# One gathered table looked up by one-hot products in the first group of a recommendation tower

### What does this kernel compute?

```python
e = stack([tbl_f[ids[:, f]] for f in range(26)], axis=1)          # 2048 x 26 x 128
combined = concatenate([dense[:, None, :], e], axis=1)            # 2048 x 27 x 128
z = einsum('bfd,bgd->bfg', combined, combined)[:, iu, ju]         # 351 pairs
h = maximum(concatenate([z, dense], axis=1) @ W_top1 + b_top1, 0) # 479 -> 512
h = maximum(h @ W_top2 + b_top2, 0)                               # 512 -> 256
y = h @ W_top3
```

### What does the change do?

Table 23 is no longer gathered in the first group: each of that group's two tiles has 15 gathers in place of 16, and its last batch has three. Its 1250 rows are loaded as they are (0.64 MB, as 8 rows and 2 rows for each of 125 partitions) between the fifth and the sixth of the ten resident tables. Its ids are spread over the partitions by one more small product, VectorE makes its one-hots in two instructions between the third and the fourth one-hot, and TensorE multiplies in ten fp32 products after the fifth one-hot product. ScalarE copies the result to `featT`. The places it uses are those of buffers that are written later (`gram`, `x1_high`, `x1_low`). The groups after the first gather table 23 as before.

```diff
+FIRST_TABLE = 23
+FIRST_ROWS = 2
+GATHERED = [N_GATHERED - (1 if q == 0 else 0) for q in range(GROUPS)]
+FIRST_AFTER = 5
-BATCHES = [[min(PER_BANK, N_TABLES - x - i) for i in range(0, N_TABLES - x, PER_BANK)] for x in ONEHOTS]
+BATCHES = [[min(PER_BANK, n - i) for i in range(0, n, PER_BANK)] for n in GATHERED]
...
             for i in range(N_ONEHOT):
+                if i == FIRST_AFTER:
+                    for part, rows, unit in first_parts:
+                        src = tables[FIRST_TABLE][rows, :].rearrange("(p k) d -> p (k d)", k=unit)
+                        for p in (slice(0, LOAD_PARTS), slice(LOAD_PARTS, OH_PARTS)):
+                            sp.dma_start(first_raw[p, part], src[p, :]).then_inc(first_table_loaded, 16)
...
+            def spread_first_ids():
+                nc.tensor.matmul(ps_t[0][:, 0:GCOLS], ident_r[:, N_ONEHOT:].to_broadcast([N_ONEHOT + 1, 128]),
+                                 ids_cast[:, :], start=True, stop=True).then_inc(first_ids_spread, 1)
+
+            def first_table_product():
+                pe.wait_ge(first_table_loaded, 64)
+                pe.wait_ge(first_onehot_made, 2)
+                n = OH_ROWS + FIRST_ROWS
+                for k in range(n):
+                    rows = first_onehot[0:OH_PARTS, k, :] if k < OH_ROWS else first_onehot_end[0:OH_PARTS, k - OH_ROWS, :]
+                    last = nc.tensor.matmul(ps_t[1][:, 0:GCOLS], first_raw[:, k * DIM:(k + 1) * DIM], rows,
+                                            start=(k == 0), stop=(k == n - 1))
+                last.then_inc(first_used, 1)
...
                 pe.wait_ge(gathered[slot], 16 * count)
+                if n == 0:
+                    pe.wait_ge(first_onehot_made, 2)
+                if n == 1:
+                    pe.wait_ge(first_copied, 1)
...
                 for i in range(first, ONEHOTS[q]):
                     onehot_product(q, i)
+                    if q == 0 and i == FIRST_AFTER - 1:
+                        first_table_product()
                     for k in batches_after(q, i):
                         transpose_batch(q, 0, k)
...
-            make_onehots(0, 0, ONEHOT_BUFS + 1)
+            make_onehots(0, 0, ONEHOT_BUFS)
+            dve.wait_ge(first_ids_spread, 1)
+            for place, rows_at in ((first_onehot, row_id), (first_onehot_end, first_id)):
+                shape = [128, rows_at.shape[1], GCOLS]
+                nc.vector.tensor_tensor(
+                    place[:, :, :], ps_t[0][:, 0:GCOLS].unsqueeze(1).to_broadcast(shape),
+                    rows_at[:, :].unsqueeze(2).to_broadcast(shape), ALU.is_equal).then_inc(first_onehot_made, 1)
+            make_onehot(0, ONEHOT_BUFS)
...
+                    if q == 0 and i == FIRST_AFTER:
+                        act.wait_ge(first_used, 1)
+                        nc.scalar.activation(features(SPLIT - 1, 1),
+                                             ps_t[1][:, 0:GCOLS].rearrange("d (f m i) -> d f m i", f=1, i=PER_HALF),
+                                             ACT.Copy).then_inc(first_copied, 1)
```

More of the change, by code:

```diff
@@ L28 @@
 ONEHOT_TABLES = [f for f in range(N_TABLES) if TABLE_ROWS[f] == SMALL][:N_ONEHOT]
-TABLE_ORDER = [f for f in range(N_TABLES) if f not in ONEHOT_TABLES] + ONEHOT_TABLES
+FIRST_TABLE = 23
+FIRST_ROWS = 2
+TABLE_ORDER = [f for f in range(N_TABLES) if f not in ONEHOT_TABLES + [FIRST_TABLE]] + [FIRST_TABLE] + ONEHOT_TABLES
 N_RESIDENT = min(ONEHOTS)
@@ L184, in build, with first @@
         featT = sb("featT", [128, SLOTS * GMM * HALVES, FEATURES, PER_HALF])
+        with ExitStack() as ctx1:
+            def first(name, shape):
+                return ctx1.enter_context(nc.sbuf_tensor(name, shape, fp32))
+            first_raw = first("first_raw", [OH_PARTS, (OH_ROWS + FIRST_ROWS) * DIM])
+            first_onehot_end = first("first_onehot_end", [128, FIRST_ROWS, GCOLS])
         gram = sb("gram", [GRAM_ROWS, SLOTS, PER_HALF, PAIR_G, GMM])
@@ L191, in build @@
         row_id = sb("row_id", [128, OH_ROWS])
-        ident_r = sb("ident_r", [N_ONEHOT, N_ONEHOT], fp32r)
+        first_id_int = sb("first_id_int", [128, FIRST_ROWS], i32)
+        first_id = sb("first_id", [128, FIRST_ROWS])
+        ident_r = sb("ident_r", [N_ONEHOT + 1, N_ONEHOT + 1], fp32r)
         x1 = sb("x1", [128, KT1, GCOLS])
-        with nc.sbuf_tensor("ids_cast", [N_ONEHOT, GCOLS], fp32r) as ids_cast:
+        with nc.sbuf_tensor("first_onehot", [128, OH_ROWS, GCOLS], fp32) as first_onehot:
             pass
@@ L198, in build @@
         x1_low = sb("x1_low", [128, KT1, GCOLS], fp32r)
+        with nc.sbuf_tensor("ids_cast", [N_ONEHOT + 1, GCOLS], fp32r) as ids_cast:
+            pass
         h2 = sb("h2", [128, M2, GCOLS])
@@ L243, in build @@
         table_loaded = [sem(f"table_loaded{i}") for i in range(N_ONEHOT)]
+        first_table_loaded = sem("first_table_loaded")
+        first_ids_spread = sem("first_ids_spread")
+        first_onehot_made = sem("first_onehot_made")
+        first_used = sem("first_used")
+        first_copied = sem("first_copied")
         table_high_made = sem("table_high_made")
@@ L363, in late_weights @@
                     low[:, k, :])
+        first_parts = [(slice(0, OH_ROWS * DIM), slice(0, SMALL), OH_ROWS),
+                       (slice(OH_ROWS * DIM, (OH_ROWS + FIRST_ROWS) * DIM), slice(SMALL, TABLE_ROWS[FIRST_TABLE]), FIRST_ROWS)]
         def group_ids(q, first, last):
@@ L457, in _ @@
                 .then_inc(row_ids_made, 1)
+            pool.iota(first_id_int[:, :], pattern=[[1, FIRST_ROWS]], base=SMALL, channel_multiplier=FIRST_ROWS)\
+                .then_inc(row_ids_made, 1)
             pool.wait_ge(ids_loaded, 16)
@@ L489, in spread_ids @@
                 table = table_of(0, i)
-                nc.tensor.matmul(ps_m[i % 2][:, 0:GCOLS], ident_r[:, table:table + 1].to_broadcast([N_ONEHOT, 128]),
+                nc.tensor.matmul(ps_m[i % 2][:, 0:GCOLS], ident_r[:, table:table + 1].to_broadcast([N_ONEHOT + 1, 128]),
                                  ids_cast[:, :], start=True, stop=True).then_inc(ids_spread, 1)
+            def spread_first_ids():
[10 more added lines that the diff above has]
+                last.then_inc(first_used, 1)
             def onehot_product(q, i):
@@ L688, in _ @@
                 spread_ids(i)
+            spread_first_ids()
             pe.wait_ge(ident_ready, 2)
@@ L824, in _ @@
             nc.vector.tensor_copy(row_id[:, :], row_id_int[:, :]).then_inc(row_ids_cast, 1)
+            dve.wait_ge(row_ids_made, 2)
+            nc.vector.tensor_copy(first_id[:, :], first_id_int[:, :]).then_inc(row_ids_cast, 1)
             nc.vector.memset(x1[96:128, 0:PAIR_KT, :], 1.0).then_inc(setup_done, 1)
@@ L827, in _ @@
             dve.wait_ge(ident_ready, 2)
-            nc.vector.tensor_copy(ident_r[:, :], ident[0:N_ONEHOT, 0:N_ONEHOT]).then_inc(setup_done, 1)
+            nc.vector.tensor_copy(ident_r[:, :], ident[0:N_ONEHOT + 1, 0:N_ONEHOT + 1]).then_inc(setup_done, 1)
             dve.wait_ge(first_ids_loaded, 16)
-            nc.vector.tensor_copy(ids_cast[:, :], ids_by_table[0:N_ONEHOT, 0, :]).then_inc(ids_casted, 1)
-            dve.wait_ge(row_ids_cast, 1)
-            make_onehots(0, 0, ONEHOT_BUFS + 1)
+            nc.vector.tensor_copy(ids_cast[:, :], ids_by_table[0:N_ONEHOT + 1, 0, :]).then_inc(ids_casted, 1)
+            dve.wait_ge(row_ids_cast, 2)
+            make_onehots(0, 0, ONEHOT_BUFS)
[6 more added lines that the diff above has]
+            make_onehot(0, ONEHOT_BUFS)
             for i in range(N_SPLIT):
@@ L913, in _ @@
         def _(act):
-            act.dma_start(ids_by_table[0:N_ONEHOT, 0, :], ids_t[0:1, :].rearrange("o (i s) -> (o i) s", i=N_ONEHOT))\
+            act.dma_start(ids_by_table[0:N_ONEHOT + 1, 0, :],
+                          ids_t[0:1, :].rearrange("o (i s) -> (o i) s", i=N_ONEHOT + 1))\
                 .then_inc(first_ids_loaded, 16)
@@ L1117 @@
     by_table = inputs["ids"].reshape(TILE, GROUPS, SLOTS, N_TABLES).transpose(3, 1, 2, 0)
-    inputs["ids_t"] = by_table[ONEHOT_TABLES].transpose(1, 0, 2, 3).reshape(GROUPS, N_ONEHOT * GCOLS)
+    inputs["ids_t"] = by_table[ONEHOT_TABLES + [FIRST_TABLE]].transpose(1, 0, 2, 3).reshape(GROUPS, -1)
     names = ["dense_t", "ids", "ids_t"] + [f"tbl_{f}" for f in range(N_TABLES)]
```

### What does the profiler show before the change?

How to read it: one execution, slowest core, us unless ns; L and a number is a source line. 1 busy time by engine, 2 the same in 40 slices (tenths; PEclk the granted TensorE clock), 3 DMA queues, 4 the chain that set the end, 5 groups by cost and what they waited for, 6 DMA issues and landing times.

```text
span 350.4 us, 9992 instructions
## 1 busy us (share of the span) xinstructions
PE 324.2 (93%) x4346; PEld 311.2 (89%) x4346; DVE 246.7 (70%) x214; ACT 140.1 (40%) x278; POOL 247.6 (71%) x269
## 2 busy tenths in 40 slices
PE   6968899998999989998999989998999989999577
PEld 5857898988999989988999989998999989999576
DVE  7799979973798557973499547984499636943432
ACT  2578765462423332352414423243413424243312
POOL 5777777777777777777777777777777777777220
PEclk9999999999999999999999999999999999999699
DMA  5999555544446435444355444364354444324110
GB/s 180 239 257 305 201 95 110 141 161 93 90 107 199 101 77 103 134 159 94 72 118 163 135 88 95 98 204 94 71 109 128 164 91 103 97 54 94 34 24 2
DMA packets 59906, 42.78 MB, mean 122 GB/s; under 512 B 47437, under 2 KB 52168, under 8 KB 59863
## 3 DMA queue, kind: packets, MB, share of 16 engines
q1 hardware_dynamic: 50514, 24.99, 27.4%
q0 software_dynamic: 8560, 16.97, 19.9%
q10 hardware_dynamic: 789, 0.18, 0.3%
HBM read 36.72 MB, written 5.20 MB: 120 GB/s over the span
## 4 chain that ended last, share of the span: by engine, by line
PE 44%; POOL 31%; issue 13%; DMA 9%; SPq 2%; ACT 1%; DVE 1%; ACTq 0%; DVEq 0%; POOLq 0%
POOL emb L469 31%; PE ps_p L517 26%; PE gram_banks L559 7%; DMA emb<-in_tbl_dram,ids_all 4%; PE ps_t L533 3%; DMA table_raw<-in_tbl_dram 3%; SPq L385 2%; PE ps_m L592 2%; PE ps_m L590 2%; PE ps_m L591 2%; DMA x<-last_gram 1%; PE gram_banks L570 1%; DVE last_gram L776 1%; ACT featT L935 0%; PE ps_m L490 0%
## 5 line engine op out<-in xcount | busy, mean ns | idle before, releaser
L469 POOL DMA_INDIRECT emb<-in_tbl_dram,ids_all x256 | 243.0, 949 | 79.5 <-issue 73.8
L760 DVE TENSOR_TENSOR onehot_own<-ids_by_table,ps_m 128x2048 fp32r<-128x2048 int32 x49 | 110.3, 2281 | 19.3 <-PE ps_p L517 17.0
L517 PE MATMUL ps_p<-onehot_own,table_high 125*128 125x256 f32 x432 | 105.9, 287 | 4.0 <-issue 1.7
L517 PE MATMUL ps_p<-onehot_own,table_low 125*128 125x256 f32 x432 | 102.9, 279 | 0.0
L517 PEld LDWEIGHTS ps_p<-onehot_own,table_high 125*128 125x128 f32 x432 | 81.2, 188 | 5.6 <-issue 2.3
L517 PEld LDWEIGHTS ps_p<-onehot_own,table_low 125*128 125x128 f32 x432 | 81.3, 188 | 0.0
L935 ACT ACTIVATE featT<-ps_p 128x512 f32<-128x512 f32 x40 | 26.3, 659 | 76.1 <-PE ps_p L517 76.1
L760 DVE TENSOR_TENSOR onehot_shared<-ids_by_table,ps_m 128x2048 fp32r<-128x2048 int32 x21 | 47.9, 2281 | 10.9 <-ACT h L1027 10.9
L559 PEld LDWEIGHTS gram_banks<-featT 128*52 128x52 f32 x1920 | 48.8, 128 | 4.3 <-issue 3.2
L559 PE MATMUL gram_banks<-featT 128*52 128x52 f32 x1920 | 50.6, 213 | 1.5 <-ACT featT L935 0.8
L517 PE MATMUL ps_p<-onehot_shared,table_high 125*128 125x256 f32 x192 | 47.0, 285 | 1.9 <-issue 1.8
(11 more groups left out here) (86 smaller groups left out, 373.6 us busy)
## 6 DMA issues: line engine op xcount, KB each, us to landing
ids_by_table<-in_ids_t_dram SPq DMA_DIRECT2D x7, 896.0 KB
gram_dram<-gram SPq DMA_DIRECT2D x60, 84.5 KB
table_raw<-in_tbl_dram SPq DMA_DIRECT2D x10, 448.0 KB
emb<-in_tbl_dram,ids_all POOLq DMA_INDIRECT x256
ids_by_table<-in_ids_t_dram SPq DMA_DIRECT2D x7, 384.0 KB, 3.8
w_raw<-in_W_top_dram SPq DMA_DIRECT2D x1, 1024.0 KB, 22.8
x<-in_dense_t_dram SPq DMA_DIRECT2D x7, 128.0 KB
x<-gram_dram SPq DMA_DIRECT2D x7, 78.0 KB
```

The source lines that it names most:

```text
L469: pool.indirect_dma_start(out=emb[:, slot, k, :], out_offset=None, in_=tables[GATHERED_TABLES[f]][:, :], in_offset=bass.IndirectOffsetOnAx ...
L517: last = nc.tensor.matmul(onehot_rows(q, i, 1), part[:, table, dims], rows[:, k, :], start=(k == 0 and part is table_high), stop=(k == OH_ ...
L760: nc.vector.tensor_tensor(onehots[onehot_place(q, i)], ids_at.unsqueeze(1).to_broadcast(shape), rows_at.unsqueeze(2).to_broadcast(shape), ...
```

### How fast was the old version?

| | before |
|---|---|
| median of 3 runs | 351.54 us |
| profiled execution, its time | 352.23 us |
| profiled execution, its span | 350.4 us |
| PE busy | 324.2 us (93%) |
| VectorE (DVE) busy | 246.7 us (70%) |
| ScalarE (ACT) busy | 140.1 us (40%) |
| GpSimd (POOL) busy | 247.6 us (71%) |
| moved by DMA | 42.78 MB |
| share of the chain that ended last | PE 44%, POOL 31%, issue 13%, DMA 9% |
| granted TensorE clock, mean | 0.99 |

### What was predicted before the run?

The prediction took GpSimd's gathers to bound the kernel: 2.5 us saved less a 2.1 us stop left a net gain of 0.4 us, so 351.54 - 0.4 = 351.1 us, range 349.5 to 352.6 us.

### Did it help?

Slower: a run takes 0.76% more time than it did.

The kernel became slower: 354.29 us against 351.58 us (medians of 7 runs each), a ratio of 1.0076 with a 95% interval of 1.0054 to 1.0098. Measured a second time on another chip the same kernel stood at 1.0040 (1.0020 to 1.0061), so the two measurements put the loss at 2.7 and 1.4 us. The first trace of it belongs to one of its slower executions (356.0 us, span 353.9 us), and sizes are therefore read from both traces.

A forecast was written before the change was run, and what follows sets the result against it.

The forecast's parts named there:

- two gathers of 1.25 us saved: First group, GpSimd: two of 256 back-to-back gathers go, 2.5 us, reaching the end only if GpSimd never has to stop.
- GpSimd has the bound in the kernel before: Whole kernel: GpSimd sets the end, with a gather every 1.25 us without a gap, the last at 323.11 us.
- It stops once, because the ten products stand ahead of the first transposes: Seventh batch's first gather: asked for at 32.28 us, buffer free at 34.35 us, so GpSimd stands still 2.1 us.
- VectorE's sequence: First group: ten added row blocks of comparisons take 2.9 us, 1.78 us of idle absorbs part, the sequence moves 1.1 us.
- The added 0.64 MB could delay the tables behind it: Load ahead of later tables: 2.4 us delay, TensorE frees the buffer that much later, 353.5 us; slower by over 0.2% had 0.20.
- TensorE leaves the first group about 4 us late and catches up; GpSimd keeps the bound: After the first group: TensorE, about 4 us late, catches up before the end, having waited 8.0 us for gathers over the run.
- Behind the last gather nothing changes: Part after the last gather: the prediction counted no change of time there, without saying so.

### Why was the prediction wrong: the gathers did not keep their length, and the end did not keep its clock?

The forecast was 351.1 us, practically no change, from one sum: two gathers of 1.25 us saved, 2.1 us of it lost again where GpSimd stops for a buffer, and nothing else. The kernel took 354.29 us against 351.58 us, and 0.4% more than the kernel before in a second measurement. The main cause: the change brings VectorE's 0.96 us subtraction for `x1_low` to 0.30 to 0.50 us ahead of the start of a gather in four to six of the groups, and stops GpSimd once in the first group; by the stop and the longer gathers GpSimd loses all that the two gathers saved, and its last gather starts 1.05 us (first trace) or 0.08 us (second trace) later than in the kernel before. With that subtraction cut to 12 columns in all its uses but the first the changed kernel ran at 0.9982 of the kernel before, where the whole change had run at 1.0076 and 1.0040; the same cut in the kernel before changed nothing (1.0003). The two traces are 3.5 and 2.2 us longer than that of the kernel before, and the larger part of this, 2.4 and 2.1 us, lies behind the last gather: 1.5 us of it is a lower clock, which went away with the cut too. Why it does is open.

- **GpSimd has the bound in the kernel before.** Right. It never stopped, and its gathers came every 1.25 us up to the last at 323.11 us.
- **It stops once, because the ten products stand ahead of the first transposes.** Right in place, too large in size: 1.49 us over the usual gap in place of 2.1 us. The products took 4.51 us (4.6 forecast), but VectorE's sequence slipped less. Its fourth one-hot came 1.0 us later and its fifth only 0.44 us, since another idle of 0.47 us took up the rest. With the products behind the first transposes 1.2 us of the stop were gone and the kernel ran at 1.0001, so the stop is a part of the loss; most of the long gathers were still there.
- **The added 0.64 MB could delay the tables behind it.** This was the way to 353.5 us. ScalarE did wait 2.33 us for the next table (2.4 us were forecast), but VectorE still had other work, and by the trace the wait did not reach TensorE. No run took the load alone away.
- **TensorE leaves the first group about 4 us late and catches up; GpSimd keeps the bound.** This step failed. TensorE was 3.05 us late at the first Gram products (45.08 against 42.03 us), it caught up as forecast, and GpSimd did not stop again. But catching up took until 245 us, and its price was put at nothing: the sum counted every gather at 1.25 us whatever the other engines did. Up to 245 us TensorE waited for no gather. In those groups its period is its own, 39.2 us, and no longer the 32 gathers of 40 us. The subtraction follows TensorE, so it moved against the gathers and started 0.30 to 0.43 us ahead of one of them; six gathers took 0.4 to 0.5 us more. In the first trace of the change all that is over 0.94 us in its long gathers is 3.3 us, and 1.1 us in the kernel before. GpSimd's own account is then -2.50 (two gathers) + 1.49 (stop) + 2.2 (longer gathers) - 0.08 (start) = +1.1 us, and the last gather did start 1.05 us later. In the second trace, with four such gathers, the same account gives -2.50 + 1.55 + 1.3 - 0.15 = +0.2 us, and it started 0.08 us later.
- **Behind the last gather nothing changes.** Silently assumed, and wrong too: that part took 29.7 and 29.4 us in the two traces against 27.3 us. In both, the granted clock fell to 0.50 during the last layer-1 products, behind a wait of 2.6 or 2.7 us. Sixteen of them came every 0.21 us in place of 0.12 us, about 1.5 us in all. The other 0.9 and 0.6 us lie between the start of the last gather and the landing of the last features (16.1 and 15.8 us against 15.2 us). The kernel with the products behind the transposes has the same fall and 29.5 us. The other five traces have no fall there and take 27.3 to 28.0 us, although one of them (the kernel before with ten products more) has a wait of 2.5 us too. So the fall is seen in all three traces that have the added work and the whole subtraction, and in no other; what calls it was not tried and stays open. Every figure of this part is from single executions. Of the executions without a trace only the mean granted clock is known. Over all executions for which it is known, it was 0.998 or more in 21 of 70 executions of the kernels without the ten products, and never above 0.995 in the 47 of the kernels with them. That alone does not make a kernel slower, for the kernel before with ten products more is among these 47 and ran at 1.0005.

What each side does alone: with ten products more in the kernel before, their result unused, and all its gathers, no loss was measured (1.0005, interval 0.9981 to 1.0030). TensorE was 1.8 us late in the second group and waited for a gather again in that same group. With the two gathers left out and nothing added, GpSimd is at first 2.6 us ahead, four gathers took 1.32 to 1.47 us, and only 1.3 us was gained (0.9962). No kernel that was tried gained the 2.5 us of two gathers in full. An argument from the rows for why the meeting repeats: 31 gathers of 1.25 us are 38.7 us, and with 0.5 us of lengthening they are 39.2 us, which is TensorE's period. The same meeting thus comes again each group (the starts are 0.43, 0.33, 0.33 and 0.34 us into the subtraction, group by group) until TensorE waits once more. In the kernel with the products behind the transposes the subtraction came every 39.2 us up to the last group, and it met a gather in all six. That this locks was not tested by itself.

What the subtraction has that other work of VectorE has not is two tensors in SBUF as inputs. In the eight traces, behind the first 10 us of each, 48 gathers took over 0.96 us, and all 48 begin inside such an operation. Of the gathers that begin inside a comparison (1087) or a copy (108), which have an operand in PSUM, none took longer.

The Trainium skill, SBUF — State Buffer, section "SBUF: two separate sides", says that VectorE and GpSimd share one pair of ports as an exclusive lock, which a VectorE operation with two SBUF inputs can hold against a GpSimd operation that reads SBUF. The traces agree on the side of the gather, which takes its row numbers from SBUF: those that start 0.05 to 0.79 us into the 0.96 us subtraction end 1.76 to 1.78 us after its start, that is 0.8 us after its end, however early they began. They do not show the other side, that whichever starts first blocks the other for a whole instruction: with a gather begun 0.34 us ahead of it the subtraction took its usual 0.96 us. That it is this lock, and not something else that two SBUF inputs bring with them, no run here shows.

### What carries over to other kernels?

Where one engine issues transfers back to back and sets the end, its rate need not be a constant: list its long instructions, and see which operation of another engine they overlap and at what distance. Before counting a saving on such an engine, ask which engine takes over the pace, for how many periods, and where the periodic operations of the others come to lie then; a kernel that waits in step every period may owe its clean timing to that wait. Work added ahead of the step that frees a buffer is paid by whoever waits for the buffer, and the same work just behind that step may cost less.

### What did the runs show of the hardware?

- A gather that starts from 0.05 to 0.79 us into a VectorE subtraction of two fp32 SBUF operands (0.96 us) ends 1.76 to 1.78 us after the subtraction's start (0.94 us long when free, 0.99 to 1.73 us so). One that starts 0.01 us into it (316.88 against 316.87 us, kernel before) or ahead of it is not lengthened, nor is one from 0.86 us on. With the gather 0.01 or 0.03 us behind the subtraction's start it was the subtraction that took longer, 1.00 us (that same one) and 1.02 us (236.69 us, kernel before with ten products more).
- VectorE's comparisons (2.28 us), which have one operand in PSUM, show no such effect in the kernel before: of the 24 gathers up to 33 us, many of which start inside one, all took 0.94 or 0.95 us but the first two (1.18 and 0.97 us). Nor do its copies out of PSUM (0.69 us): the gather that began 0.13 us into one (315.32 us, first trace of the change) took 0.94 us.
- A shorter operation of the same kind as the subtraction, a `scalar_tensor_tensor` of three SBUF operands (0.48 us, at 131.51 us of the kernel before), lengthened the gather that began 0.17 us into it to 1.13 us. The subtraction over 256 columns (0.42 us, at 51.96 us of the kernel with two gathers less and nothing added) lengthened one that began 0.19 us into it to 1.04 us.
- Ten fp32 products of 256 columns took 4.51 us in both kernels that have them, 0.45 us each, where a split pair (two fp32r products of the high and the low part) takes 0.24 us.
